# Query and uncertainty products of the second stage: from four fp32 products to twelve fp16 ones each, and behind the last Q

## The chip, the cores and the metric

The kernel runs on one core of a Trainium2 chip. The metric is the device time of one execution in microseconds (us). A core has TensorE (matrix products into the PSUM banks), VectorE, ScalarE and GpSimd (element-wise work), and queues that start DMA transfers. Each engine works through its own instructions in order; semaphores are the only ties between engines.

## The reference

x is 32 batches of 64 tokens with 512 features, 2048 tokens in all. First comes attention with a context:

```python
q = layernorm(x) @ Wq                    # 32 heads of 128
k, v = ctx @ Wk, ctx @ Wv                # 8 heads of 128; q and k are then rotated
logits = 30 * tanh(q k^T * 0.0884 / 30)  # masked, softmax over the 64 keys
x = x + (weights @ v) @ Wo
```

Then, on h = layernorm(x), the second stage:

```python
query = h @ Wq2.T                                   # 512 -> 64
scores = (query @ Wr.T) @ (aux_keys @ Wr.T).T / sqrt(48) + log_rel    # 128 slots
top 8 of scores; w = softmax of (query @ aux_keys.T / 8 + log_rel) over those 8
aux_out = (w @ aux_values) @ Wvd.T @ Wvu.T
learned = gelu(h @ Wu1.T + bu1) @ Wu2.T + bu2       # uncertainty, 512 -> 128 -> 1
u = clip(0.5 * norm_var(h) + 2.5 * sigmoid(learned), 0, 5)
gate = sigmoid(w1 * clip((u - 0.5) / 1.5, 0, 1) + bias)   # 0 below 0.05
x = x + h + gate * aux_out
```

`h @ Wq2.T` is called query here and `h @ Wu1.T` uncertainty; these two products are what the change is about.

## The kernel before

The tokens are four groups of 512, and each group is four tiles of 128. The work is 32 bodies, n = 0 to 31, one for each pair of a key head and a group. The large products are fp16 in three passes: each operand is split into a high fp16 part and a low one (what the high part leaves), and high x high, high x low and low x high are added up in a PSUM bank (`products` over `PASSES`, L371 to L377). ScalarE makes the high parts (`q_high`, `p_high`, `a_high`, `v_high`), GpSimd the low parts of q and of the probabilities (`q_low`, `p_low`), VectorE those of the attention output, of k and of v (`a_low`, `k_low`, `v_low`).

Every engine's order is written out by hand. On TensorE, body n does: the scores of n; then for h = 0 to 3 the product Q(h) of the next body m = n + 1 and the output product O(h) of body n - 1, with the row sums after h = 0 and 1; K of the next body between Q(3) and O(3); at the end `values(n,0)`, V of the next body and `values(n,1)`. VectorE rotates every Q and K out of its PSUM bank (`rotate_q`, `rotate_k`), adds every O to the residual (`add_output`) and takes the reciprocals of the row sums (`inverse_sum`). Each reciprocal goes to DRAM and back, spread over the partitions, by three transfers of the SP queue (`spread`, L328 to L337); GpSimd then makes the probabilities, ScalarE their high part and GpSimd their low part.

The second stage of a group starts when its attention is complete. Groups 0 and 1 have it woven into bodies: 27 and 29 carry the first half (`first`), 28 and 30 the second (`second`). Group 2 lies in the last body, 31, and group 3 in the tail behind it. Body 25 sets up the weights: products rk and av, their copies on ScalarE, and av2 in `set_up_last`. In the first half, for group g:

- VectorE: `open_statistics`, `open_variance`, `open_normalise` (xn, L1410).
- TensorE: `hidden` transposes xn into two PSUM banks (L570), chunks 0 and 1 behind the sums of h = 1, chunks 2 and 3 behind Q(2).
- ScalarE: `hidden_copy` takes each chunk to SBUF as fp32 (L895), into the space of the context tiles `cT`.
- TensorE, behind O(2): `query` and `uncertainty`, each four fp32 products of 128 x 512 over the chunks; behind Q(3): `routed_query` (L587), `slot_logits` (L593), K, `routes` (L601), O(3).
- ScalarE: `query_copy` (L899), `uncertainty_copy` (L903), `routed_copy`, `uncertainty_square`, ahead of `q_high(3)`.
- VectorE, behind the rotation of Q(3): `logits` (L1431), `routing_scores` (L1436), `gelu_argument` (L1421), then `rotate_k` and `add_output(3)`; later `gelu`, `choose`, `keep_chosen`, `shift`.

TensorE's first `values` waits for `logits` and `routing_scores`, since they read the two banks that it writes.

ScalarE's queue in a first-half body, between the exponentials and `q_high(3)`, is (L963 to L1005): `q_high(0)`; copies 0, 1; `p_high(n,0)`; `q_high(1)`; copies 2, 3; `p_high(n,1)`; `q_high(2)`; query, uncertainty and routed copies; `q_high(3)`.

In the tail VectorE copies chunks 0 and 1 of group 3 and ScalarE 2 and 3 (L1580, L1066), and the query products wait for each chunk by itself (L758 to L766). In the trace the names of tiles that share space stand for one another: `cT` is also the transposed hidden state, `xT` the second stage's weights and scores, `c_raw` the uncertainty z, `w_raw` the query copy.

## Time and profile before

| | us |
|---|---|
| median of three runs | 1114.1 |
| the three runs | 1112.87, 1114.1, 1114.65 |
| the profiled execution, its own time | 1115.54 |
| its span in the trace | 1113.7 |
| TensorE busy | 1070.3 |
| VectorE busy | 875.7 |
| ScalarE busy | 386.7 |
| GpSimd busy | 461.6 |

The rows below come from the one profiled execution, whose own time is 1.8 us above its span and 1.4 us above the median. Times in the timeline are counted from the span's start. A matmul record's end is modelled and overlaps the next one by some 0.1 to 0.2 us, so lengths on TensorE are best read from start to start. An fp32 product leaves two records.

### The profile page before, as it was taken

How to read it: one execution, taken by the hardware profiler on the slowest of the kernel's cores; microseconds unless marked ns; L12 is line 12 of the kernel's file. 1: busy time of each engine (PE TensorE's matmuls, PEld its weight loads, DVE VectorE, ACT ScalarE, POOL GpSimd, SP SyncE). 2: the span in 40 equal slices, each digit the busy share in tenths (PEclk: the TensorE clock that was granted, in tenths of full speed). 3: DMA queues.
4: the chain of work that ended last, by engine and by line, in shares of the span. 5: the costliest groups of instructions: out<-in, count | busy, mean ns of one | idle time of the engine just before them, and what ended most of it. 6: DMA issues, size and time to landing. Idle time of an engine off the chain costs nothing.

```text
span 1113.7 us, 18610 instructions
## 1 busy us (share of the span) xinstructions
PE 1070.3 (96%) x7512; PEld 564.7 (51%) x7512; DVE 875.7 (79%) x1298; ACT 386.7 (35%) x665; POOL 461.6 (41%) x377
## 2 busy tenths in 40 slices
PE   8988999999999999999999999999999999999886
PEld 6554555455555555555544555555454454454443
DVE  6978887877788878878777778788768767768587
ACT  4555322233333333333232333333323323332324
POOL 4664444443433344443444333344434333433415
PEclk9989999999999999999999999999999999999998
DMA  9101201111111211111111111111200000000004
GB/s 371 48 18 55 67 23 41 44 44 44 44 42 36 67 34 44 44 43 31 33 44 44 44 44 43 35 44 63 79 20 21 20 1 20 20 2 20 20 1 151
DMA packets 45860, 53.13 MB, mean 48 GB/s; under 512 B 3792, under 2 KB 37200, under 8 KB 45136
## 3 DMA queue, kind: packets, MB, share of 16 engines
q1 hardware_dynamic: 44336, 49.65, 13.6%
q10 hardware_dynamic: 1440, 2.30, 0.6%
q8 instruction: 59, 0.97, 0.4%
q14 instruction: 25, 0.20, 0.1%
HBM read 47.48 MB, written 4.46 MB: 47 GB/s over the span
## 4 chain that ended last, share of the span: by engine, by line
PE 75%; DVE 17%; ACT 2%; issue 2%; POOL 2%; DMA 1%; ACTq 0%; DVEq 0%; SPq 0%
PE proj_ps L374 37%; PE out_ps L374 25%; PE pv_ps L445 4%; DVE rot_s L1279 4%; PE score_ps L423 3%; PE score_ps L431 2%; DVE rot_c L1276 2%; DVE rot_c L1284 2%; PE pv_ps L374 1%; DVE attn L1245 1%; DVE xn L1410 1%; DVE rden_c L1318 1%; DMA m_u<-mask_t_dram 1%; DVE bn L1394 1%; DVE x_res L1338 1%
## 5 line engine op out<-in xcount | busy, mean ns | idle before, releaser
L374 PE MATMUL out_ps<-w,attn 128*128 128x512 f16 x1536 | 352.7, 380 | 0.2 <-DVE w L1245 0.2
L374 PE MATMUL proj_ps<-xT,w 128*128 128x512 f16 x1524 | 350.6, 380 | 2.0 <-DVE rden L1279 1.1
L374 PEld LDWEIGHTS out_ps<-w,attn 128*128 128x128 f16 x1536 | 150.0, 98 | 183.0 <-issue 5.1
L374 PEld LDWEIGHTS proj_ps<-xT,w 128*128 128x128 f16 x1524 | 141.8, 98 | 178.4 <-issue 19.9
L1122 POOL TENSOR_TENSOR qT<-rot_c,qT 128x512 f16<-128x512 f32 x128 | 149.0, 1164 | 154.9 <-ACT qT L823 154.9
L1276 DVE TENSOR_TENSOR rot_c<-proj_ps,cos_q 128x512 f32<-128x512 f32 x128 | 87.7, 685 | 148.0 <-PE proj_ps L374 147.8
L1168 POOL TENSOR_TENSOR e<-e,mask 128x512 f32<-128x512 f32 x64 | 80.8, 1284 | 238.0 <-ACT e L947 238.0
L1279 DVE TENSOR_TENSOR rot_s<-proj_ps,sin_q 64x512 f32<-64x512 f32 x256 | 176.1, 688 | 3.4
L839 ACT CAST prob<-e 128x512 f16<-128x512 f32 x64 | 39.5, 618 | 350.1 <-POOL e L1173 350.1
L1173 POOL TENSOR_TENSOR e<-e,rden 128x512 f32<-128x512 f32 x64 | 81.1, 1267 | 187.0 <-DMA rden<-rden_d 187.0
L1284 DVE TENSOR_TENSOR rot_c<-rot_c,rot_s 128x512 f32<-128x512 f32 x155 | 138.7, 895 | 5.4
L823 ACT CAST qT<-rot_c 128x512 f16<-128x512 f32 x128 | 78.8, 616 | 164.1 <-DVE rot_c L1284 161.7
L1245 DVE SCALAR_TENSOR_TENSOR attn<-pv_ps,attn 128x512 f16<-128x512 f32 x128 | 82.2, 684 | 26.3 <-ACT attn L845 25.1
L1338 DVE SCALAR_TENSOR_TENSOR x_res<-out_ps,x_res 128x512 f32<-128x512 f32 x128 | 87.4, 683 | 12.4 <-PE out_ps L374 12.1
L374 PE MATMUL proj_ps<-w,cT 128*128 128x128 f16 x1536 | 93.2, 221 | 0.0
L374 PEld LDWEIGHTS proj_ps<-w,cT 128*128 128x128 f16 x1536 | 87.9, 99 | 6.8 <-issue 6.7
L1177 POOL TENSOR_TENSOR prob<-e,prob 128x512 f16<-128x512 f32 x64 | 84.9, 1326 | 3.2 <-ACT prob L839 3.2
L374 PE MATMUL proj_ps<-cT,w 128*128 128x512 f16 x372 | 85.4, 379 | 0.0
L845 ACT ACTIVATE attn<-pv_ps 128x512 f16<-128x512 f32 x128 | 69.2, 592 | 45.2 <-PE pv_ps L445 45.2
L445 PE MATMUL pv_ps<-prob,v 64*128 64x256 f16 x768 | 54.3, 275 | 13.1 <-DVE xT L1271 6.1
L1318 DVE RECIPROCAL rden_c<-score_ps 128x128 f32<-128x128 f32 x64 | 60.6, 947 | 0.0
L374 PEld LDWEIGHTS proj_ps<-cT,w 128*128 128x128 f16 x372 | 36.2, 98 | 43.4
(210 smaller groups left out, 914.8 us busy)
## 6 DMA issues: line engine op xcount, KB each, us to landing
w_raw<-weights_dram SPq DMA_DIRECT2D x28, 640.0 KB, 3.9
rden<-rden_d SPq DMA_DIRECT2D x128, 128.0 KB, 2.9
x_res<-x_dram SPq DMA_DIRECT2D x3, 1024.0 KB, 18.0
out_dram<-x_res SPq DMA_DIRECT2D x12, 256.0 KB, 2.0
w<-weights_dram SPq DMA_DIRECT2D x2, 640.0 KB, 12.6
cT<-ctx_t_dram SPq DMA_DIRECT2D x4, 256.0 KB, 5.3
x_res<-x_dram ACTq DMA_DIRECT2D x4, 256.0 KB, 5.5
cT<-ctx_t_dram SPq DMA_DIRECT2D x1, 1024.0 KB, 13.6
```

The lines of the kernel that those rows point to most:

```text
L374: last = nc.tensor.matmul(out_ap, a, b, start=i == 0, stop=i == len(terms) - 1)
L445: last = nc.tensor.matmul(pv_ps[j][:, cols], v[rows, a, 2 * f + pp, :], prob[rows, b, f, cols], start=i == 0, stop=i == 2)
L823: nc.scalar.copy(qT[:, 0, h, :], rot_c[:, h % 2, :]).then_inc(q_hi, 1)
L1122: nc.gpsimd.tensor_tensor(qT[:, 1, h, :], rot_c[:, h % 2, :], qT[:, 0, h, :], ALU.subtract).then_inc(q_lo, 1)
L1168: nc.gpsimd.tensor_tensor(by_batch(e[:, f, :]), by_batch(e[:, f, :]), over_batches(mask01[:, :]), ALU.mult).then_inc(masked, 1)
L1173: nc.gpsimd.tensor_tensor(e[:, f, :], e[:, f, :], rden[:, f, :], ALU.mult).then_inc(probs, 1)
L1177: nc.gpsimd.tensor_tensor(prob[:, 1, f, :], e[:, f, :], prob[:, 0, f, :], ALU.subtract).then_inc(p_lo, 1)
L1245: return nc.vector.scalar_tensor_tensor(out=dst, in0=src, scalar=scale, in1=hi, op0=ALU.mult, op1=ALU.subtract)
L1276: nc.vector.tensor_tensor(by_batch(pair[0]), by_batch(bank[:, :]), over_batches(cos), ALU.mult)
L1279: last = nc.vector.tensor_tensor(by_batch(pair[1][to, :]), by_batch(bank[of, :]), over_batches(sin[of, :]), ALU.mult)
L1284: return nc.vector.tensor_tensor(pair[0], pair[0], pair[1], ALU.add)
L1338: nc.vector.scalar_tensor_tensor(out=tile, in0=out_ps[p % 2][:, :], scalar=1.0 / (A_SCALE * W_SCALE), in1=tile, op0=ALU.mult, op1=ALU.add) ...
```

## The change

- The hidden state is kept as two fp16 parts. `hidden_copy` on ScalarE now writes the high part as fp16 for every chunk, in the tail too; a new `hidden_low` on VectorE reads the same PSUM bank, subtracts the high part and writes the low one. The transposes of chunks 2 and 3 wait for `hidden_low` of chunks 0 and 1.
- The weights of query and uncertainty, 768 columns, are split once in body 25 after scaling by 16: the high part on ScalarE behind `q_high(1)` and ahead of the copies of rk and av, the low part on VectorE at the body's end ahead of `split_w_lo`. `query_copy` and `uncertainty_copy` divide by 16.
- Query and uncertainty become 12 fp16 products each. In bodies 27 and 29 they move from behind O(2) to behind Q(3). `slot_logits`, with the wait for z, moves behind K.
- ScalarE's queue: copies 2 and 3 move ahead of `p_high(n,0)` and `q_high(1)`; the query, uncertainty and routed copies move behind `q_high(3)`.
- VectorE's queue: `hidden_low` of chunks 0, 1 behind the rotation of Q(1) and ahead of `add_output(1)`, of chunks 2, 3 behind that of Q(2); `rotate_k` moves ahead of `logits`, `routing_scores` and `gelu_argument`. In the last body the two pairs stand behind `inverse_sum` 0 and 1.
- In the tail VectorE does the four lows and no copies.

```diff
...
 P_SCALE = 2.0**10
+FFN_SCALE = 2.0**4
 A_SCALE = 2.0**4
...
         fw, choice = spare[0], spare[1]
-        hT = aux = spare[NG:]
+        aux = spare[NG:]
         at = F_STAY + (-F_STAY) % 16
...
         SHARED = range(1, TILES - TPG)
+        fw16 = sb("fw16", [P, 2, F_LR], F16)
         top = sb("top", [P, TPG, TOPK])
...
             "h_bn", "h_mv", "h_veps", "h_pow", "h_ok", "h_sq", "h_res", "h_var"))
-        hT_dve = sem("hT_dve")
+        hT_lo, fw_hi, fw_lo = sem("hT_lo"), sem("fw_hi"), sem("fw_lo")
         (hT_ps, query_ps, unc_ps, rq_ps, logit_ps, route_ps, learned_ps, wT_ps, aux_ps) = map(sem, (
...
                     if c >= 2:
-                        pe.wait_ge(hT_ok, KC * g + c - 1)
+                        pe.wait_ge(hT_lo, KC * g + c - 1)
                     for p in range(TPG):
...

-            def query(g, bank):
-                pe.wait_ge(hT_ok, KC * (g + 1))
-                products(bank[0:BOT, :], [
-                    (fw[:, F_Q + c * BOT:F_Q + (c + 1) * BOT], hT[g][:, c * GROUP:(c + 1) * GROUP])
-                    for c in range(KC)]).then_inc(query_ps, 1)
+            def hT(g, part, c):
+                return xt(cT, g, part, c)
+            def query(g, bank, free=KC):
+                terms = [(a, b, c) for a, b in ((0, 0), (1, 0), (0, 1)) for c in range(KC)]
+                pe.wait_ge(fw_lo, 1)
+                pe.wait_ge(hT_lo, KC * g + free)
+                for i, (a, b, c) in enumerate(terms):
+                    if i < KC:
+                        pe.wait_ge(hT_ok, KC * g + c + 1)
+                    if b == 1:
+                        pe.wait_ge(hT_lo, KC * g + c + 1)
+                    last = nc.tensor.matmul(bank[0:BOT, :], fw16[:, a, F_Q + c * BOT:F_Q + (c + 1) * BOT], hT(g, b, c),
+                                            start=i == 0, stop=i == len(terms) - 1)
+                last.then_inc(query_ps, 1)

...
                 products(bank[:, :], [
-                    (fw[:, F_U1 + c * UNC:F_U1 + (c + 1) * UNC], hT[g][:, c * GROUP:(c + 1) * GROUP])
-                    for c in range(KC)]).then_inc(unc_ps, 1)
+                    (fw16[:, a, F_U1 + c * UNC:F_U1 + (c + 1) * UNC], hT(g, b, c))
+                    for c in range(KC) for a, b in PASSES]).then_inc(unc_ps, 1)

...
                         if first is not None:
+                            query(first, pv_ps[0])
+                            uncertainty(first, pv_ps[1])
                             routed_query(first, pv_ps[0])
-                            pe.wait_ge(z_ok, first + 1)
-                            slot_logits(first, pv_ps[1])

...
                         if first is not None:
+                            pe.wait_ge(z_ok, first + 1)
+                            slot_logits(first, pv_ps[1])
                             routes(first, pv_ps)
...
                         hidden(first, pv_ps, (0, 1))
-                    if h == 2 and first is not None:
-                        query(first, pv_ps[0])
-                        uncertainty(first, pv_ps[1])
                 if first is not None:
...
                         last.then_inc(hT_ps, 1)
-            for c in range(KC):
-
-                if c < KC // 2:
-                    pe.wait_ge(hT_dve, c + 1)
-                else:
-                    pe.wait_ge(hT_ok, KC * g + c - KC // 2 + 1)
-                last = nc.tensor.matmul(pv_ps[0][0:BOT, :], fw[:, F_Q + c * BOT:F_Q + (c + 1) * BOT],
-                                        hT[g][:, c * GROUP:(c + 1) * GROUP], start=c == 0, stop=c == KC - 1)
-            last.then_inc(query_ps, 1)
+            query(g, pv_ps[0], 1)
             pe.wait_ge(ones_ok, 1)
...
                     act.wait_ge(hT_ps, KC * g + c + 1)
-                    nc.scalar.copy(hT[g][:, c * GROUP:(c + 1) * GROUP], banks[c % 2][:, :]).then_inc(hT_ok, 1)
+                    at = 2 * PART * g + c * GROUP
+                    nc.scalar.copy(cT[:, at:at + GROUP], banks[c % len(banks)][:, :]).then_inc(hT_ok, 1)

...
                 act.wait_ge(query_ps, g + 1)
-                nc.scalar.copy(queryT, bank[0:BOT, :]).then_inc(query_ok, 1)
+                nc.scalar.activation(queryT, bank[0:BOT, :], ACT.Copy, scale=1.0 / FFN_SCALE).then_inc(query_ok, 1)

...
                 act.wait_ge(unc_ps, g + 1)
-                nc.scalar.activation(z, bank[:, :], ACT.Identity, bias=fw[:, F_B1:F_B1 + 1]).then_inc(z_ok, 1)
+                nc.scalar.activation(z, bank[:, :], ACT.Identity, bias=fw[:, F_B1:F_B1 + 1],
+                                     scale=1.0 / FFN_SCALE).then_inc(z_ok, 1)

...
                     hidden_copy(first, pv_ps, (0, 1))
+                    hidden_copy(first, pv_ps, (2, 3))
                 if ln != 2:
...
                 if n == FFN_SETUP:
+                    act.wait_ge(ffn_in, 32)
+                    nc.scalar.activation(fw16[:, 0, :], fw[:, 0:F_LR], ACT.Copy, scale=FFN_SCALE).then_inc(fw_hi, 1)
                     act.wait_ge(rk_ps, 1)
...
                     nc.scalar.copy(avT, pv_ps[1][0:VB, 0:SLOTS]).then_inc(av_ok, 1)
-                if first is not None:
-                    hidden_copy(first, pv_ps, (2, 3))
                 if ln is None:
...
                     nc.scalar.copy(av2, pv_ps[0][:, :]).then_inc(av2_ok, 1)
+                if second is not None:
+                    values_copy(second, pv_ps, (0, 1))
+                if ln == NG - 1:
+                    p_high(n, 1)
+                q_high(m, 3)
                 if first is not None:
...
                     uncertainty_square(first)
-                if second is not None:
-                    values_copy(second, pv_ps, (0, 1))
-                if ln == NG - 1:
-                    p_high(n, 1)
-                q_high(m, 3)
                 if ln == 2:
...
             nc.scalar.activation(log_var[:, :], hvar[:, :], ACT.Ln, bias=1.0).then_inc(lv_ok, 1)
-            for c in range(KC // 2, KC):
-                act.wait_ge(hT_ps, KC * g + c + 1)
-                nc.scalar.copy(hT[g][:, c * GROUP:(c + 1) * GROUP], late_hidden[c][:, :]).then_inc(hT_ok, 1)
+            hidden_copy(g, late_hidden, range(KC))
             gelu_function(g - 1)
...

+            def hidden_low(g, banks, chunks):
+                for c in chunks:
+                    dve.wait_ge(hT_ok, KC * g + c + 1)
+                    at = 2 * PART * g + c * GROUP
+                    nc.vector.tensor_tensor(cT[:, at + PART:at + PART + GROUP], banks[c % len(banks)][:, :],
+                                            cT[:, at:at + GROUP], ALU.subtract).then_inc(hT_lo, 1)
             def gelu_argument(g):
...
                         xt_low(ln, (0, 1))
+                    if h in (1, 2) and first is not None:
+                        hidden_low(first, pv_ps, (0, 1) if h == 1 else (2, 3))
                     if h == QPK - 1:
...
                             xt_low(ln, (0, 1))
+                        if n > 0:
+                            rotate_k(m)
                         if first is not None:
...
                             gelu_argument(first)
-                        if n > 0:
-                            rotate_k(m)
                         if ln == NG - 1:
...
                     nc.vector.tensor_scalar(half_b2[:, :], fw[:, F_S + 2:F_S + 3], 0.5, None, ALU.mult).then_inc(half_ok, 1)
+                    dve.wait_ge(fw_hi, 1)
+                    minus(fw16[:, 1, :], fw[:, 0:F_LR], FFN_SCALE, fw16[:, 0, :]).then_inc(fw_lo, 1)
                     split_w_lo(KV_HEADS * CHUNKS - 1, w_raw[:, :], late=1)
...
             inverse_sum(n, 0)
+            hidden_low(g, proj_ps, (0, 1))
             add_output(n - 1, 1)
             inverse_sum(n, 1)
+            hidden_low(g, proj_ps, (2, 3))
             add_output(n - 1, 2)
...
             open_normalise(g)
-            for c in range(KC // 2):
-                dve.wait_ge(hT_ps, KC * g + c + 1)
-                nc.vector.tensor_copy(hT[g][:, c * GROUP:(c + 1) * GROUP], late_hidden[c][:, :]).then_inc(hT_dve, 1)
+            hidden_low(g, late_hidden, range(KC))
```

## Rows read from the trace of the kernel before

**Rows 1.** The page, busy time and the chain that ended last, by engine.

```profile
PE 1070.3 (96%) x7512; PEld 564.7 (51%) x7512; DVE 875.7 (79%) x1298; ACT 386.7 (35%) x665; POOL 461.6 (41%) x377
...
PE 75%; DVE 17%; ACT 2%; issue 2%; POOL 2%; DMA 1%; ACTq 0%; DVEq 0%; SPq 0%
```

**Rows 2.** The chain in order of time: start, us, what.

```profile
852.47 5.18 PE proj_ps L374 x24
```

**Rows 3.** Timeline of TensorE in body 27: start, us, instruction, [idle before, releaser].

```profile
880.71 1.04 PE L570 MATMUL pv_ps<-consts_sb,xn 128*128 128x128 f32 x8
881.59 2.75 PE L374 MATMUL out_ps<-w,attn 128*128 128x512 f16 x12
886.21 7.28 PE L374 MATMUL pv_ps<-cT,xT 128*64 128x512 f32 x16 [1.87 <-ACT cT L895]
893.32 2.75 PE L374 MATMUL proj_ps<-xT,w 128*128 128x512 f16 x12
...
901.86 2.76 PE L374 MATMUL out_ps<-w,attn 128*128 128x512 f16 x12
...
909.12 0.83 PE L445 MATMUL pv_ps<-prob,v 64*128 64x256 f16 x12 [0.95 <-DVE attn L1245]
```

**Rows 4.** Timeline of ScalarE in body 27.

```profile
885.09 1.07 ACT L895 COPY cT<-pv_ps 128x512 f32<-128x512 f32 x2
```

**Rows 5.** Timeline of VectorE in body 27.

```profile
876.44 0.95 DVE L1318 RECIPROCAL rden_c<-score_ps 128x128 f32<-128x128 f32 x1
...
879.99 0.68 DVE L1338 SCALAR_TENSOR_TENSOR x_res<-out_ps,x_res 128x512 f32<-128x512 f32 x1
...
896.11 0.69 DVE L1276 TENSOR_TENSOR rot_c<-proj_ps,cos_q 128x512 f32<-128x512 f32 x1 [10.95 <-PE proj_ps L374]
...
898.85 0.68 DVE L1431 SCALAR_TENSOR_TENSOR xT<-pv_ps,xT 128x512 f32<-128x512 f32 x1
```

**Rows 6.** Timeline of GpSimd in body 27.

```profile
882.74 1.27 POOL L1173 TENSOR_TENSOR e<-e,rden 128x512 f32<-128x512 f32 x1 [7.68 <-DMA rden<-rden_d]
...
892.23 4.51 POOL L1187 TENSOR_TENSOR x_res<-x_res,xn 128x2048 f32<-128x2048 f32 x1
```

**Rows 7.** Line 1271 (`xt_low`): count, duration min/median/max in ns, first and last start.

```profile
L1271 DVE TENSOR_TENSOR xT<-pv_ps,xT x10: 674/680/692, 19.1 to 98.9; 128x512 f16<-128x512 f32 x10
```

**Rows 8.** Timelines of bodies 24 to 26: ScalarE, VectorE, TensorE, in this order.

```profile
801.99 0.85 ACT L790 ACTIVATE w<-w_raw 128x768 f16<-128x768 f32 x1
...
817.45 0.25 ACT L976 COPY xT<-pv_ps 48x128 f32<-48x128 f32 x1
...
802.98 0.95 DVE L1245 SCALAR_TENSOR_TENSOR w<-w_raw,w 128x768 f16<-128x768 f32 x1
...
836.87 1.49 DVE L1245 SCALAR_TENSOR_TENSOR w<-w_raw,w 128x1280 f16<-128x1280 f32 x1 [0.19 <-ACT w L790]
...
818.17 1.12 PE L561 MATMUL pv_ps<-cT,xT 32*128 32x512 f32 x2
...
838.42 2.76 PE L374 MATMUL out_ps<-w,attn 128*128 128x512 f16 x12 [0.23 <-DVE w L1245]
```

**Rows 9.** Timelines of the last body: TensorE, then VectorE.

```profile
1054.13 0.83 PE L445 MATMUL pv_ps<-prob,v 64*128 64x256 f16 x12
...
1052.61 1.29 DVE L1245 SCALAR_TENSOR_TENSOR attn<-pv_ps,attn 128x512 f16<-128x512 f32 x2 [4.62 <-ACT attn L845]
```

**Rows 10.** Timelines of the tail: TensorE, then VectorE.

```profile
1078.95 5.23 PE L764 MATMUL pv_ps<-cT,xT 128*64 128x512 f32 x8 [4.53 <-DVE cT L1582]
...
1084.83 0.95 PE L609 MATMUL score_ps<-xT,c_raw 128*128 128x1 f32 x8
...
1073.81 4.49 DVE L1416 TENSOR_TENSOR hvar<-hvar,rstd 128x4 f32<-128x4 f32 x1
...
1081.62 0.68 DVE L1426 SCALAR_TENSOR_TENSOR c_raw<-c_raw 128x512 f32<-128x512 f32 x1
```

**Rows 11.** A stretch of the tail: its us, TensorE's busy time, granted clock, DMA share, GB/s.

```profile
1081.00:1082.00 1.00, 1.00 (x2) 0.50 0.00 0
```

## The prediction, as it was written before the result was known

> **What bounds the kernel now.** I read the page first: TensorE is busy 96% of the span and stands for 75% of the chain that ended last, VectorE for 17% [rows 1]. So an edit is worth what it takes out of TensorE's queue, unless another engine then makes TensorE wait. The chain in order of time gives the pace of fp16 products of 512 columns: 24 in 5.18 us, 0.216 each [rows 2]. Then the timeline of body 27, the first of two (27 and 29) that carry first-half work, engine by engine [rows 3 to 6]; then the set-up bodies [rows 8], the last body [rows 9] and the tail [rows 10, 11].
>
> What body 27 shows: behind O(2), started at 881.59, TensorE stands 1.87 us until the last `hidden_copy`. Query and uncertainty, 8 fp32 products in 16 records, then take 7.28 us (0.91 a product), 7.11 to the start of the last Q at 893.32. Before the second `values` it stands 0.95 us for `a_low` [rows 3]. The copies of chunks 2 and 3 run only at 885.09 [rows 4], because ScalarE's queue has `p_high(n,0)` and `q_high(1)` ahead of them, and these follow GpSimd's product at 882.74, which waited for the denominators' DMA [rows 6]. VectorE is idle 10.95 us up to the last Q [rows 5].
>
> **The products.** Eight fp32 products become 24 fp16 ones, 5.18 us: 1.93 less than 7.11 per group, 2.1 less by the records. For groups 0 and 1 this lies on TensorE's path: -1.95 each.
>
> **The stall ahead of them.** `hidden_copy(2,3)` now stands ahead of `p_high` and starts with its transposes, which began at 880.71 [rows 3]. The new wait is on VectorE. `hidden_low` subtracts an SBUF tile from a PSUM bank into fp16; that form took 0.68 us [rows 7], and I count 1.3 for a pair. The first pair goes at 879.99, where `add_output` was [rows 5]: c0 done 880.67, c1 881.3. Chunk 2's transposes are thus not held, chunk 3's by perhaps 0.1. `add_output(1)` and the reciprocal behind it move 1.2 back, and so does the rotation of Q2; it ends near 885.4, the second pair of lows near 886.7. Meanwhile TensorE runs O(2) from 881.7 to 884.3 and the last Q to 886.9. So query finds its lows done with 0.2 us to spare, and the 1.87 us stall is gone. If the pair is late, the cost is that lateness alone, at most the pair's 1.3 us.
>
> The low parts cost VectorE 2.6 us per body; what hides them is its idle 10.95 us. At one point a rule of the chip bears on this price. The row: an operation on 4 columns took VectorE 4.49 us from 1073.81 [rows 10], beside GpSimd's 2048-column addition, which takes 4.51 [rows 6]; the form of `hidden_low` never took over 0.692 [rows 7]. The Trainium skill (GPSIMD Engine Reference, Specifications) says that GpSimd's SBUF interfaces are shared with VectorE, with contention for VectorE instructions in a two-port mode or with two SBUF inputs. By that `hidden_low`, with its one SBUF input, stays at 0.68, and the trace agrees; were it held as the small operation was, for one 1.27 us GpSimd product each time, the four could lengthen a body by up to 5 us, and nothing would be left of the gain.
>
> **Behind the last Q.** On the new clock query runs from 886.9 to 889.5, uncertainty to 892.1; `routed_query` then needs `query_copy`. That copy is now behind `p_high(n,1)`, `q_high(2)` and `q_high(3)` on ScalarE. The first reciprocal began at 876.44 and took 0.95, and GpSimd's product began at 882.74, 5.35 after its end [rows 5, 6]. The second reciprocal now ends near 882.75, so its product starts at 888.1 and ends at 889.4. With about 0.55 per operation of ScalarE (1.07 for two in a row [rows 4]) p_high is done at 889.9, q_high(2) at 890.5, q_high(3) (its rotation ends near 890.0) at 891.1, query_copy at 891.6. TensorE wants it at 892.1: no wait, 0.5 to spare. From the last Q's start to O(3) were 8.54 us [rows 3], 5.9 without Q, of which K is 2.6: now rq, K, slot logits and routes run to 898.0, O(3) to 900.6. K's rotation now precedes `logits` and `routing_scores`. A rotation takes 2.74 (896.11 to 898.85 [rows 5]); K's product ends near 895.7, its rotation at 898.5, or 899.0 if a subtraction of GpSimd's is in its way, the two scores at 899.8 to 900.3. TensorE needs them at 900.6: no wait.
>
> **The second stall.** The 0.95 us came from VectorE doing scores, gelu argument and K's rotation in a row after the routes. K's rotation now starts 2.2 us before the routes end, so `a_low(n,0)` ends near 903.3; the second `values` is reached at 904.3 (900.6 and the 3.7 that lay between O(3)'s end and the stall). That stall goes too; the other end is that all 0.95 stays. After it all offsets into body 28 are the old ones.
>
> Per body: -1.95 - 1.87 - 0.95 + 0.1 = -4.7. Two bodies: **-9.4**.
>
> **Set-up.** ScalarE gets the high split of 768 columns ahead of the copies of rk and av; such a split took 0.85 us. The copies began at 817.45 and TensorE's `set_up_last` at 818.17, directly behind Q; with both ready near 818.6 it stands 0.45. VectorE gets the low split, 0.95 by its row, ahead of `split_w_lo`, behind which O(0) of body 26 already stood 0.23; 0.19 of it falls into VectorE's own wait for ScalarE there, and about 0.1 into the overlap of operations in a row; 0.65 is paid [rows 8]. Together **+1.1**, between 0 (both hidden after all) and 1.8 (both in full).
>
> **Last body, group 2.** Query shrinks by 1.05, but `values(n,1)` behind it, which started at 1054.13, needs `a_low(n,0)`: 1052.61 and 1.29, 1053.90 [rows 9]. Gain **-0.2**. The uncertainty product behind the last O gains 1 us and then TensorE waits for VectorE's normalisation anyway: nothing. The lows there lie where VectorE waits for O products: nothing, at most 0.7 if one meets an `add_output`.
>
> **Tail, group 3.** The 4.49 us operation ends at 1078.3 and copies follow. Query started at 1078.95, after 4.53 us without work, and took 5.23 [rows 10]; the granted clock was 0.50, that is 1.2 GHz, still from 1081 to 1082 [rows 11]. Four fp32 products take 3.64 at full clock (half of 7.28); 1.6 more means that some 3.2 us ran at half. Now ScalarE copies all four chunks and VectorE takes the lows: c0 high at 1079.1, low 1079.8, so query starts 0.85 later. With 3.2 us at half clock again, 7.4 products run at 0.43 and 4.6 at 0.22: 4.2 us, end 1084.0 against 1084.2 before. All at full clock it is 1082.4, all at half 1085.0. On VectorE the chain to `gelu` (old end 1082.3) moves 2.1 back to 1084.4; `learned_part`, which needs it, stood at 1084.83 [rows 10]. So I take **0**, between -0.4 and +1.0. The uncertainty product shrinks by 1 us, but VectorE's choice of slots, not it, leads to the end: nothing.
>
> Sum: -9.4 + 1.1 - 0.2 = -8.5; with the records' 2.1 for the products, -8.8; I take **-8.7**. The profiled execution took 1115.54 for a span of 1113.7, so it would come to 1106.8; the median before is 1114.1, 1.4 lower, and gives **1105.4**.
>
> **Rivals.** (a) The stalls are moved, not removed: query waits for the lows, or `routed_query` for its copy, as long as before. Then only products count: -3.9 + 1.1 - 0.2 = -3.0, 1111.1; with half the stalls back 1108.3. For it: four queues meet there, with margins of 0.2 and 0.5 us. Against: none is over its mark in the walk. (b) The tail loses: half clock throughout query and late lows, +1.0: 1106.4. (c) Slower: the second reciprocal stands behind two lows, and its DMA, `p_high(n,1)`, the two `q_high` and `query_copy` are one chain that ends at `routed_query`. It decides from 0.5 us of lateness on; then each us costs one in both bodies. From -8.7 to +2.5, 1116.6, takes 5.6 a body, so the chain 6.1 late, a round trip of 11.4 where 5.35 was seen. Nothing in the rows is so late. (d) Set-up hidden, nothing lost at chunk 3: -10.0, 1104.1; with the tail's best 1103.7.
>
> **Chances.** Forecast 0.60, b 0.12, d 0.08, a (from half the stalls to all) 0.15, still weaker gains 0.03, c 0.02. A difference of 0.2%, 2.2 us, is about what a measurement can tell from none. Faster 0.93, same 0.04, slower 0.03. Range 1103.0 to 1109.5: from below d, since the stalls' and products' sizes are each known to some tenths, into a.
>
> **What would show it.** Group 0's 24 products in 5.2 us directly behind the last Q; from O(2)'s start to the second `values` 22.7 to 22.9 us instead of 27.53, with no stall over 0.3; 0.4 us of stall at `set_up_last`, 0.9 at O(0) of body 26; in the tail, query's end within 0.5 us of before, counted from the 4.49 us operation. Wrong if query, `routed_query` or the first `values` waits over 0.5 us in bodies 27 and 29, if the lows take more than 0.7 each, or if the clock falls there.

## The result, and the profile after

The changed kernel took 1106.8 us (median of 5 runs, 1105.7 to 1109.5); the kernel before, run beside it, took 1114.3 us (5 runs, 1112.9 to 1117.1). The ratio is 0.9932, with a 95% interval of 0.9915 to 0.995: faster by 0.7%. The forecast was 1105.4 in a range of 1103.0 to 1109.5. The profiled execution of the changed kernel took 1108.1 for a span of 1106.3 (forecast for it: 1106.8), against 1115.54 and 1113.7.

The row of busy times on the page of the changed kernel, beside [rows 1]:

```profile
PE 1063.7 (96%) x7544; PEld 563.5 (51%) x7544; DVE 879.3 (79%) x1313; ACT 388.4 (35%) x668; POOL 464.4 (42%) x377
```

TensorE is still the bound. Timeline of TensorE in body 27 of the changed kernel (start, us, instruction); it answers to [rows 3]:

```profile
882.11 1.16 PE L572 MATMUL pv_ps<-consts_sb,xn 128*128 128x128 f32 x8
883.10 2.75 PE L376 MATMUL out_ps<-w,attn 128*128 128x512 f16 x12
885.69 2.75 PE L376 MATMUL proj_ps<-xT,w 128*128 128x512 f16 x12
888.38 2.78 PE L588 MATMUL pv_ps<-cT,fw 128*64 128x512 f16 x12
891.09 2.76 PE L376 MATMUL pv_ps<-cT,fw 128*128 128x512 f16 x12
893.78 1.05 PE L600 MATMUL pv_ps<-w_raw,xT 64*48 64x512 f32 x2
...
899.44 2.76 PE L376 MATMUL out_ps<-w,attn 128*128 128x512 f16 x12
...
905.69 0.83 PE L447 MATMUL pv_ps<-prob,v 64*128 64x256 f16 x12
```

No row has a bracket: TensorE waits for nothing. Query stands directly behind the last Q, and from the start of O(2) to the second `values` it is 905.69 - 883.10 = 22.59 us, where before it was 27.53. The chain of waits shows the same from the other end. The kernel before (start, us, what), then the changed one, in this stretch:

```profile
883.52 1.05 DVE rot_c L1284
884.57 0.61 ACT qT L823
885.18 0.98 ACT cT L895 x2
...
886.21 7.28 PE pv_ps L374 x16
```

```profile
883.27 2.59 PE out_ps L376 x12
...
891.15 2.70 PE pv_ps L376 x12
```

Before, the chain leaves TensorE for VectorE's rotation and ScalarE's `q_high` and copies; after, it stays on TensorE through O(2), the last Q, query and uncertainty. VectorE and ScalarE of the changed kernel there, beside [rows 4, 5]:

```profile
881.27 1.28 DVE L1428 TENSOR_TENSOR cT<-pv_ps,cT 128x512 f16<-128x512 f32 x2
...
886.61 1.28 DVE L1428 TENSOR_TENSOR cT<-pv_ps,cT 128x512 f16<-128x512 f32 x2
...
897.57 0.69 DVE L1281 TENSOR_TENSOR rot_c<-proj_ps,consts_sb 128x512 f32<-128x512 f32 x1 [6.26 <-PE proj_ps L376]
```

```profile
882.77 1.12 ACT L900 CAST cT<-pv_ps 128x512 f16<-128x512 f32 x2 [2.52 <-PE pv_ps L572]
...
892.11 0.59 ACT L904 ACTIVATE w_raw<-pv_ps 64x512 f32<-64x512 f32 x1
```

The four lows took the 2.6 us that were counted, out of VectorE's idle time. Its longest wait was 10.95 us ahead of the last Q's rotation; now it is 6.26 us ahead of K's. Over the whole body VectorE is idle for 8.5 us where it was 15.3.

**Where the time went, stage by stage.** The stages are read from TensorE's timeline, from the 24-product `scores` of one body to those of the next:

| stage, us | before | after | difference |
|---|---|---|---|
| to the scores of body 25 | 800.44 | 800.51 | +0.07 |
| body 25 | 33.56 | 34.20 | +0.64 |
| body 26 | 30.48 | 31.06 | +0.58 |
| body 27 | 45.40 | 40.67 | -4.73 |
| body 28 | 37.55 | 37.59 | +0.04 |
| body 29 | 45.39 | 40.67 | -4.72 |
| body 30 | 37.70 | 37.82 | +0.12 |
| scores of body 31 to the 4.49 us operation | 43.29 | 43.43 | +0.14 |
| to the second `learned_part` of the tail (group 2) | 11.02 | 11.01 | -0.01 |
| to the end | 28.87 | 29.34 | +0.47 |

They sum to -7.4, the difference of the spans. In the experiments below these stages are compared rather than whole times: what lies ahead of body 25 is the same work in all kernels but the last one, and ends anywhere from 796.0 to 801.1 us, so one execution's total can't show a difference of 1 us. Bodies 26, 27 and 29 repeat to 0.05 between kernels with the same work in them. Body 28 took 37.5 to 37.7 us and body 30 37.5 to 38.1, but once each 38.4 and 38.6, so the differences in their rows say nothing.

### The profile page after: what moved, and what is told of

The parts are those of the page before. It is cut to its first block, busy times and chain, and to the rows that moved or that the text cites. A ratio compares the mean times of both kernels' runs of the same rounds, so it can differ in the third digit from the quotient of the medians.

```text
span 1106.3 us, 18696 instructions
## 1 busy us (share of the span) xinstructions
PE 1063.7 (96%) x7544; PEld 563.5 (51%) x7544; DVE 879.3 (79%) x1313; ACT 388.4 (35%) x668; POOL 464.4 (42%) x377
## 4 chain that ended last, share of the span: by engine, by line
PE 77%; DVE 14%; DMA 2%; issue 2%; ACT 2%; POOL 2%; ACTq 0%; SPq 0%; DVEq 0%
PE proj_ps L376 38%; PE out_ps L376 25%; PE pv_ps L447 4%; PE score_ps L425 4%; DVE rot_s L1284 3%; PE score_ps L433 2%; DVE rot_c L1281 1%; DVE rot_c L1289 1%; DMA rden<-rden_d 1%; DVE attn L1250 1%; PE pv_ps L588 1%; DVE rden_c L1323 1%; DMA m_u<-mask_t_dram 1%; DVE xT L1276 1%; DMA rden_d<-rden_c 1%
## 5 line engine op out<-in xcount | busy, mean ns | idle before, releaser
L1289 DVE TENSOR_TENSOR rot_c<-rot_c,rot_s 128x512 f32<-128x512 f32 x155 | 134.5, 867 | 5.4
```

Source lines behind the costliest of these rows:

```text
L1289: return nc.vector.tensor_tensor(pair[0], pair[0], pair[1], ALU.add)
```

## The experiments

**The order alone, and the passes alone.** The first keeps fp32 products and `hidden_copy` into fp32, and takes only the new order on TensorE, ScalarE and VectorE; the second is the changed kernel with the old order.

```diff
 # the order alone: in the last quarter of the body
+                            query(first, pv_ps[0])          # still fp32
+                            uncertainty(first, pv_ps[1])
                             routed_query(first, pv_ps[0])
-                            pe.wait_ge(z_ok, first + 1)
-                            slot_logits(first, pv_ps[1])
...
 # the passes alone: these lines the other way round, query behind O(2)
```

> The kernel before with the new order alone: the eight fp32 products behind the last Q, the copies of chunks 2 and 3 ahead of p_high, the query copies behind q_high(3), K's rotation ahead of the scores; no fp16 parts, no lows, no split of the weights. Theory (the two stalls and the products are separate terms): both stalls go, 1.87 + 0.95 us in each of bodies 27 and 29, the products keep 7.1 us, set-up and tail are as before: -5.6 us against the kernel before, scores to scores of body 27 42.6 us instead of 45.4. Rival (the stalls are a matter of the fp32 products' length or come back at routed_query or at the first values): less than -3 us.

> The kernel after with the old order: fp16 passes, lows and the set-up split stay, but query and uncertainty stand behind O(2), copies 2 and 3 behind q_high(1), K's rotation behind the scores. Theory: query now waits for copy and low of chunk 3 in a row, about 0.8 us longer than the 1.87 us of before, the 0.95 us stall stays, the products give -1.95, set-up +1.3, last body and tail +0.5: together -0.5 us, that is the time before, 1113.7. Rival (the products alone carry the gain): -2.1 x 2 or more, under 1110.

Order alone: 1108.5 us, ratio 0.9943 (0.9928 to 0.9957). Passes alone: 1116.2, ratio 1.0008 (0.9992 to 1.0024), no gain at all. TensorE in body 27 of the order alone, then in bodies 27 and 29 of the passes alone, and for the latter the windows (us, TensorE busy, granted clock, DMA share, GB/s):

```profile
887.55 7.28 PE L374 MATMUL pv_ps<-cT,xT 128*64 128x512 f32 x16
894.76 1.06 PE L587 MATMUL pv_ps<-w_raw,xT 64*48 64x512 f32 x2
```

```profile
889.63 4.44 PE L588 MATMUL pv_ps<-cT,fw 128*64 128x512 f16 x12 [2.49 <-issue]
...
973.23 2.75 PE L588 MATMUL pv_ps<-cT,fw 128*64 128x512 f16 x12 [2.40 <-issue]
```

```profile
889.63:892.00 2.37, 2.37 (x8) 0.67 0.07 20
892.00:894.00 2.00, 2.00 (x7) 0.54 0.00 0
...
973.23:975.20 1.97, 1.97 (x10) 1.00 0.09 26
```

The order alone brings bodies 27 and 29 to 42.25 us each, -3.15; the passes on top of it to 40.67, -1.58 more. The passes in the old place gain 1.06 in body 29 (44.33) and lose 0.70 in body 27 (46.10), and with the price of set-up and tail (below) nothing is left of them in the whole time. There the copies are late as before, the lows come behind them, and query waits 2.49 and 2.40 us instead of 1.87 (some 2.7 was expected), and the 0.95 us ahead of the second `values` stays. The two stalls are nearly equal, and yet the products behind the first take 4.44 us and those behind the second 2.75: the granted clock is 0.67 and 0.54 in the one, half clock for most of it, and 1.00 in the other. That difference of 1.7 us is the clock's, and not the passes'.

**Which part of the order removes the first stall.** `hidden_copy` of chunks 2 and 3 goes back behind `p_high` and `q_high(1)`; query stays behind the last Q.

```diff
                     hidden_copy(first, pv_ps, (0, 1))
-                    hidden_copy(first, pv_ps, (2, 3))
...
+                if first is not None:
+                    hidden_copy(first, pv_ps, (2, 3))
                 if ln is None:
                     p_high(n, 1)
```

> The kernel after with ScalarE's copies of chunks 2 and 3 back behind p_high(n,0) and q_high(1); all else new. Theory (the place behind the last Q alone hides copy and low): the copies end about 1 us later, the lows end 0.2 us later, still ahead of query; body 27 as in the kernel after within 0.3 us, no stall at query over 0.2. Rival (it was the queue order on ScalarE that removed the 1.87 us): a stall of 1 us or more at query in both bodies, +2 to +4 us.

1106.9 us for one execution; bodies 27 and 29 both 40.67, just as in the changed kernel. ScalarE, VectorE and TensorE:

```profile
885.02 1.06 ACT L900 CAST cT<-pv_ps 128x512 f16<-128x512 f32 x2
```

```profile
885.63 1.29 DVE L1429 TENSOR_TENSOR cT<-pv_ps,cT 128x512 f16<-128x512 f32 x2 [0.26 <-ACT cT L900]
```

```profile
887.05 2.78 PE L588 MATMUL pv_ps<-cT,fw 128*64 128x512 f16 x12
```

The copies start where they started before the change [rows 4], the lows end at 886.92, and query has no bracket. So the place behind the last Q is enough; the earlier copies bring nothing that the end sees.

**Which part removes the second stall.** VectorE's rotation of K goes back behind `logits`, `routing_scores` and `gelu_argument`.

```diff
-                        if n > 0:
-                            rotate_k(m)
                         if first is not None:
                             logits(first, pv_ps[1])
                             routing_scores(first, pv_ps)
                             gelu_argument(first)
+                        if n > 0:
+                            rotate_k(m)
```

> The kernel after with K's rotation back behind logits, routing_scores and gelu_argument on VectorE. Theory (the second stall came from K's rotation being last in that row): a_low(n,0) ends 0.4 to 0.9 us after the second values could start, a stall of 0.4 to 0.9 us there in both bodies, +0.8 to +1.9 us in all. Rival (moving slot_logits behind K was what removed it): no stall, the time of the kernel after.

```profile
907.52 0.83 PE L447 MATMUL pv_ps<-prob,v 64*128 64x256 f16 x12 [0.95 <-DVE attn L1250]
```

The stall is back with its old 0.95 us, a little over what was expected, and both bodies take 41.69, +1.02. This one line of the change is worth 1 us a body.

**How much room the lows have.** Each low is done twice, the first time into a spare tile, so each pair ends later. Nothing is left out.

```diff
...
+                        for c in (0, 1) if h == 1 else (2, 3):
+                            dve.wait_ge(hT_ok, KC * first + c + 1)
+                            at = 2 * PART * first + c * GROUP
+                            nc.vector.tensor_tensor(again[:, c, :], pv_ps[c % 2][:, :],
+                                                    cT[:, at:at + GROUP], ALU.subtract)
                         hidden_low(first, pv_ps, (0, 1) if h == 1 else (2, 3))
```

> The kernel after with every hidden_low of bodies 27 and 29 done twice on VectorE (the first into a tile that nobody reads). Theory (the lows are hidden with a margin of 0.5 us and no more): chunk 2's transposes wait about 1 us for the first pair, the recipient of the second pair is query, which waits 0.7 to 1.0 us; body 27 from scores to scores 42.5 to 42.7 instead of 40.67, +4 us in all. Rival (VectorE's idle 6.3 us behind the last Q covers them): under +1 us per body. Rival (the chain of the second reciprocal, its DMA, p_high and query_copy breaks first): the wait stands at routed_query.

```profile
882.45 1.17 PE L573 MATMUL pv_ps<-consts_sb,xn 128*128 128x128 f32 x8 [1.12 <-DVE cT L1429]
883.46 2.75 PE L377 MATMUL out_ps<-w,attn 128*128 128x512 f16 x12
...
889.90 2.75 PE L589 MATMUL pv_ps<-cT,fw 128*64 128x512 f16 x12 [1.10 <-issue]
```

1112.3 us for a span of 1110.5, +4.2 against the changed kernel; bodies 27 and 29 take 43.00, +2.33 each, 0.3 more than expected. Both places wait. At the first the room is none: in the changed kernel the low of chunk 0 ends at 881.95 and the transposes of chunk 2 start at 882.11, 0.16 behind it; here the low ends at 882.31 and they start 0.14 behind it. At the second, counted from O(2)'s start, the lows end at 6.33 instead of 4.79 and query starts at 6.44 instead of 5.28: 1.54 later in, 1.16 out, so the room was 0.38 us. `routed_query` and the second `values` wait for nothing even here: what lies behind query moves with it. The four extra subtractions took 0.68 each (1.28 a pair, as they overlap), though two of them ran beside GpSimd's work.

**The set-up.** The high split goes behind the three small copies, the low split into body 26 behind a reciprocal.

```diff
-                    nc.scalar.activation(fw16[:, 0, :], fw[:, 0:F_LR], ACT.Copy, scale=FFN_SCALE).then_inc(fw_hi, 1)
                     act.wait_ge(rk_ps, 1)
...
                     nc.scalar.copy(av2, pv_ps[0][:, :]).then_inc(av2_ok, 1)
+                    nc.scalar.activation(fw16[:, 0, :], fw[:, 0:F_LR], ACT.Copy, scale=FFN_SCALE).then_inc(fw_hi, 1)
...
                         inverse_sum(n, h)
+                    if h == 0 and n == FFN_SETUP + 1:
+                        dve.wait_ge(fw_hi, 1)
+                        minus(fw16[:, 1, :], fw[:, 0:F_LR], FFN_SCALE, fw16[:, 0, :]).then_inc(fw_lo, 1)
```

> The kernel after with the weights' split moved: the high part on ScalarE behind the copy of av2 in body 25, the low part on VectorE in body 26 behind the first reciprocal, where it waits for TensorE. Theory (the split costs only by its place in two queues): the stall at set_up_last goes, that at O(0) of body 26 falls from 0.81 to about 0.23, all later stages as they were: -1.3 us, scores of body 27 at the old 864.5. Rival (VectorE has no room in body 26 either): a new stall in body 26 of 0.5 us or more.

The changed kernel, TensorE and VectorE, beside [rows 8]; then the moved set-up:

```profile
818.91 1.09 PE L563 MATMUL pv_ps<-cT,xT 32*128 32x512 f32 x2 [0.71 <-ACT xT L987]
...
839.72 2.76 PE L376 MATMUL out_ps<-w,attn 128*128 128x512 f16 x12 [0.81 <-DVE w L1250]
```

```profile
837.31 0.95 DVE L1250 SCALAR_TENSOR_TENSOR fw<-xT,fw 128x768 f16<-128x768 f32 x1
```

```profile
833.85 2.76 PE L376 MATMUL out_ps<-w,attn 128*128 128x512 f16 x12 [0.23 <-DVE w L1250]
```

```profile
838.27 1.31 DVE L1250 SCALAR_TENSOR_TENSOR fw<-xT,fw 128x768 f16<-128x768 f32 x1
```

The 0.71 us stall is gone (`set_up_last` has no bracket any more), the 0.81 is the 0.23 of before again, and body 26 takes 30.48 as before the change: the set-up's price was 0.71 + 0.58 = 1.3 us at these two places, and it can be had back. The theory's other half, all later stages as they were, missed in one place. In the last body, which the edit doesn't touch, O(1) took 4.71 us instead of 4.22 behind the same 2.26 us of idleness, and that stage 44.65 instead of 43.43; the clock there comes up again below.

The low split itself took 1.31 instead of 0.95: GpSimd's 1.16 us product from 837.61 ran beside its start. The Trainium skill (GPSIMD Engine Reference, Specifications) names VectorE instructions with two SBUF inputs among those that contend with GpSimd. This one reads two SBUF tiles and was longer by 0.36 us. The lows of body 27, which read one bank of PSUM and one tile, kept 0.68 to 0.69 beside a GpSimd operation (886.49 to 887.72); row and rule agree.

**The tail: the fourth pass.** The last stage was 0.47 us longer, and there the two products of `slot_values` stand after an idle stretch of 3.90 us, which was 3.17 before. The theory was that the shorter uncertainty product lengthened the idle stretch, and this let the clock fall. A fourth pass (low by low) in the last uncertainty product fills it.

```diff
...
-            uncertainty(g, late_unc)
+            uncertainty(g, late_unc, (*PASSES, (1, 1)))
```

> The kernel after with a fourth pass (low x low) in group 3's uncertainty product, 4 products of 0.22 us more. The tail from the first learned_part to the span's end took 28.87 us in the kernel before and 29.34 after. Theory (the shorter product leaves TensorE idle longer ahead of slot_values 2 and 3, 3.90 us instead of 3.17, so it restarts at half clock and its results come late): idle near 3.0, the two products back at 1.5 us instead of 2.08, the tail 28.9, so 0.4 us less with more work. Rival (the 0.47 us come from elsewhere, the copies or VectorE): the tail stays at 29.3 or grows.

TensorE in the changed kernel, then with the fourth pass:

```profile
1090.71 2.08 PE L640 MATMUL proj_ps<-xT 128*128 128x512 f32 x2 [3.90 <-ACT cT L941]
```

```profile
1085.81 2.08 PE L640 MATMUL proj_ps<-xT 128*128 128x512 f32 x2 [3.23 <-ACT cT L941]
```

The idle stretch is 3.23 us as wanted, and the pair still takes 2.08; the stage is 29.34. With the order alone, whose tail is that of the kernel before, the pair took 1.54 behind only 1.47 us of idleness, and the stage 29.02. The length of the idle stretch alone does not decide it: that theory falls.

**The tail: idle products in that stretch.** 14 products without use stand ahead of the last `slot_values`. An idle product here is one on a tile of ones into a bank that nobody reads.

```diff
-            slot_values(g - 1, proj_ps, (2, 3))
+            slot_values(g - 1, proj_ps, (2,))
+            pe.wait_ge(learned_ok, g)
+            keep_warm(14, third_unc)
+            slot_values(g - 1, proj_ps, (3,))
```

> The kernel after with 14 idle products in the 3.9 us gap between slot_values 2 and 3 of group 2 in the tail. The fourth pass of e5 did not bring the 0.47 us back, and there the last product still took 2.08 us for a pair at half clock. Theory (the clock falls in the gap): the last slot_values product and learned_part run at full clock, 1.1 and 0.95 us instead of 2.08 and 1.71 for their stretches, learned is there before gate's chain needs it, and the tail from the first learned_part falls from 29.34 to 28.9 us. Rival (the fall comes a set time behind the last rise whatever fills the gap, as in e7, where it came in the middle of busy products): the idle products themselves run at half clock, overrun the gap, and the tail grows by 1 us or more.

The changed kernel's window over the pair, then the filled one's timeline and window:

```profile
1090.71:1092.58 1.87, 1.87 (x2) 0.50 0.00 0
```

```profile
1090.18 1.12 PE L640 MATMUL proj_ps<-xT 128*128 128x512 f32 x2 [0.78 <-ACT cT L944]
```

```profile
1090.10:1092.10 2.00, 1.91 (x10) 1.00 0.00 0
```

The pair takes 1.12 us at full clock and the stage 28.89, -0.45. So the 0.47 us was the clock of the last few products, half in the changed kernel and 0.76 on average in the kernel before (its pair took 1.47). The pair still starts 13.77 us behind the first `learned_part` of the tail, as in the changed kernel and the kernel before (13.75 in both), so what lies ahead of it is not what cost the time. Why the clock was half after 3.90 and 3.23 us of idleness, and only partly so after 3.17 and 1.47, no run tells.

**Idle products ahead of the tail's query, and in the last body.** 20 of them ahead of the last query; in another kernel 8 ahead of the first transposes of the last body, where TensorE stands 2.27 us.

```diff
 # ahead of the tail's query
+            keep_warm(20, late_unc)
             query(g, pv_ps[0], 1)
...
 # in the last body
+            pe.wait_ge(a_lo, 2 * n)
+            keep_warm(8, pv_ps[0])
             hidden(g, proj_ps, (0, 1))
             project_o(n - 1, here, 1)
```

> The kernel after with 20 idle products (ones, 128 columns, a free bank, nobody reads them) between the last transposes and group 3's query. Theory (the clock costs the query 1.7 us, but VectorE's gelu is next to end): the clock stays at 1.00, query 2.7 us instead of 4.3, and from the start of VectorE's 4.49 us operation to learned_part 10.55 us instead of 11.01, since gelu ends then: -0.45 us. Rival (query is what leads): -1.6 us. Rival (idle products delay the query): query starts later than 6.04 us after that operation's start.

> The kernel after with 8 such idle products in the last body, in the 2.27 us in which TensorE waits for the normalised tiles ahead of its first transposes. Theory (the wait lets the clock fall to half, and O(1) behind it pays): O(1) 2.8 us instead of 4.22, the clock 1.00 through it, and as output sum 1, the second reciprocal, its DMA and the second values follow from it, the stretch from scores(31) to VectorE's 4.49 us operation falls from 43.43 to about 42.0: -1.4 us. Rival (VectorE or the DMA is ahead of O(1) there): less than -0.5.

First the changed kernel, last body and tail (beside [rows 9, 10]); then the tail with 20 idle products, its timeline and a window; then the kernel with 8 in the last body, likewise:

```profile
1031.26 4.22 PE L376 MATMUL out_ps<-w,attn 128*128 128x512 f16 x12
...
1046.26 0.83 PE L447 MATMUL pv_ps<-prob,v 64*128 64x256 f16 x12 [0.75 <-DVE attn L1250]
...
1071.99 4.32 PE L588 MATMUL pv_ps<-cT,fw 128*64 128x512 f16 x12 [5.43 <-DVE cT L1428]
```

```profile
1069.23 2.82 PE L588 MATMUL pv_ps<-cT,fw 128*64 128x512 f16 x12 [0.99 <-DVE cT L1429]
...
1073.19 0.66 PE L630 MATMUL proj_ps<-consts_sb,xT 128*128 128x128 f32 x4 [0.82 <-DVE xT L1492]
...
1079.47 4.27 PE L376 MATMUL score_ps<-cT,fw 128*128 128x512 f16 x12
```

```profile
1075.76:1083.60 7.84, 7.84 (x30) 0.57 0.24 92
```

```profile
1028.91 2.75 PE L376 MATMUL out_ps<-w,attn 128*128 128x512 f16 x12
...
1068.45 5.12 PE L588 MATMUL pv_ps<-cT,fw 128*64 128x512 f16 x12 [5.42 <-DVE cT L1430]
```

```profile
1076.50:1083.90 7.40, 7.40 (x27) 0.54 0.25 95
```

The filled places run at full clock. O(1) of the last body takes 2.75 us instead of 4.22, and the stage around it is 1.45 shorter (41.98). The tail's query takes 2.82 instead of 4.32, but of these 1.5 us the stage up to `learned_part` keeps only 0.39 (10.62): as the theory had it, VectorE is next to end, and TensorE now waits 0.82 us for it.

Half clock came elsewhere in both kernels, in work without a gap. Idle products aren't needed for that: with the order alone, whose tail has none, the late uncertainty product took 5.40 us where the kernel before took 3.70 (granted clock 0.67 from 1082.7 to 1087.9). With the tail filled, 7.84 us behind `learned_part` go at 0.57 and the late uncertainty product takes 4.27 instead of 2.76. That cost the end nothing: it only fills the idle stretch ahead of the last pair (1.15 us instead of 3.90), and the last stage is 29.31. With the last body filled, 7.40 us go at 0.54, although nothing filled the 5.42 us of idleness ahead of query, and the last stage is 29.17. The tail's query, though, takes 5.12 there and its stage 0.80 more (11.81). That the 8 idle products cause this is not shown. The kernel below that has the same 8 shows 4.18 and 10.85, and the eight kernels with neither place filled show 4.08 to 4.63 and 10.76 to 11.32. From the last scores to the end the changed kernel took 83.78 us, the one with the last body filled 82.96 and the one with the tail filled 83.49.

**Putting together what helped.** One kernel has the moved set-up and the 8 idle products of the last body; the other has these, the 20 and the 14 of the tail, and 9 ahead of the second `values` of body 24, where TensorE stands 2.60 us.

```diff
 # the second kernel, beside the edits shown above
                 project_v(m, there, g)
+                if n == GROUP_MAJOR:
+                    pe.wait_ge(k_read, m + 1)
+                    keep_warm(9, proj_ps[0])
                 values(n, 1)
```

> The kernel after with the set-up split moved (e6) and the 8 idle products in the last body (e8). Theory (stage by stage the two add up): -1.3 and -1.45, 1104.0 us by the median against 1106.8 of the kernel after, ratio to the kernel before 0.991. Rival (the clock's fall only moves on to a later stage): -1.3 alone, 1105.5.

> As e11, with idle products too ahead of group 3's query (e7), in the gap of e10 and in body 24's 2.6 us stall ahead of the second values. Theory (each gap filled is worth what it showed alone): -0.4, -0.4 and -0.9 more, 1102.3 us, ratio 0.9895. Rival (half clock comes back inside busy stretches, so filling gaps gains nothing in the end): no better than e11.

Set-up moved and last body filled: 1104.9 us (6 runs, 1104.5 to 1107.6), ratio 0.9916 (0.9895 to 0.9937). All gaps filled: 1106.4 (6 runs, 1103.9 to 1108.1), ratio 0.992 (0.9897 to 0.9944). The intervals overlap each other's and the changed kernel's 0.9915 to 0.995, so the whole times don't tell the three apart; by the stages the first keeps both gains, body 26 with 30.48 and the stage from the last scores with 41.80, and nothing in its tail takes them back: from the last scores to the end it took 82.02 us for 83.78. Its body 30 took 38.55. The second kernel was no better than the first, as its rival had it. Of all gaps filled, the tail's last 32 us show why more filling is no better. TensorE, the window over the stretch at half clock, and ScalarE's copy for the last pair:

```profile
1078.58 5.17 PE L376 MATMUL score_ps<-cT,fw 128*128 128x512 f16 x12
...
1086.62 3.29 PE L528 MATMUL score_ps<-ones_m 128*128 128x128 f32 x28
```

```profile
1073.10:1083.58 10.48, 10.48 (x32) 0.51 0.21 81
```

```profile
1086.42 0.57 ACT L950 COPY cT<-proj_ps 128x512 f32<-128x512 f32 x1
```

10.48 us go without a gap at half clock, and the stage from `learned_part` to the end takes 32.19 instead of 29.34. Most of these 2.85 us are the idle products' own. The half clock has used up the idle stretch in which the 14 lay when they were alone. The copy that the last pair needs ends at 1086.99, but the pair starts behind the 14, at 1089.74, 2.75 us later. With the tail's query filled and not this stretch, half clock came too, for 7.84 us, and the stage was 29.31.

The same pair of kernels shows what moves body 25 from run to run. The `scores` behind the second `values` of body 24, in the kernel with set-up and last body (after 2.52 us of idleness), and in the one with set-up alone (after 2.58):

```profile
798.62 2.77 PE L425 MATMUL score_ps<-qT,kT 128*64 128x256 f16 x24
```

```profile
796.74 1.50 PE L425 MATMUL score_ps<-qT,kT 128*64 128x256 f16 x24
```

The first ran at a granted clock of 0.54 (798.6 to 802.0) and its body took 34.15 us, the second at 1.00 and 32.68, as did the kernel with the gap filled (0.50 us left), where `scores` took 1.50 too. The clock falls there in some executions and not in others, with the same instructions.

## Why the prediction was right, and which of its sizes were off

- **The mechanism** was right: both stalls went, query runs directly behind the last Q, `routed_query` and the second `values` wait for nothing, and 22.59 us from O(2) to the second `values` is just under the 22.7 to 22.9 foretold. Bodies 27 and 29 gave -4.73 and -4.72 for -4.7.
- **That sum hides two terms that were off and cancel.** The products' term, -1.95, measured -1.7 by the prediction's own count from 7.11 (7.11 - 5.40): 24 products took 893.78 - 888.38 = 5.40 us, not 5.18. The rate of 0.216 was read from 24 records in a chain, and the blocks of 12 here follow each other at 2.70, 0.225 each. Removing the stalls brought 3.15 us with fp32 products, not the 2.82 of the two stalls: `slot_logits` and `routes`, now one behind the other, take 1.98 instead of 2.18, and where a stall stood O(2) and V had also ended 0.15 and 0.07 later than their usual pace (2.75 for 2.60, 2.85 for 2.78); the query product gave 0.10 of it back.
- **Chunk 3 late by 0.1** measured 0.22 (O(2) begins 17.33 us behind the scores of body 27, and 17.11 before). Half of it stands already at chunk 2, which the prediction had as not held: its transposes begin 16.34 us behind the scores, and 16.23 before. And the doubled lows show that this place has no room at all. The second pair had 0.38 us where the walk gave 0.2.
- **The step on ScalarE was not needed.** The prediction took the early `hidden_copy` for what removes the first stall. With the copies at their old time the stall is gone all the same; the place of query does it. `query_copy` ended at 892.70, 1.08 before `routed_query` started, where 0.5 was foretold. The chain in front of it went at the foretold pace: GpSimd's product began at 889.24, 5.22 behind the end of the second reciprocal, for 5.35 in the walk.
- **Set-up**: +1.1 foretold, 0.64 + 0.58 = +1.22 measured; the two stalls 0.71 and 0.81 for 0.45 and 0.9. The stall of 0.71 is a surer reading than the body's 0.64, as the clock alone moves body 25 by up to 1.5 us (32.68 and 34.15 above).
- **Last body**: -0.2 foretold, +0.14 measured. As foretold, the second `values` waits for `a_low`, now for 0.75 us. 0.22 of the miss is that `a_low` began 0.22 later, and this was left out: behind an idle stretch that the change left as it was (2.27 us, 2.26 before) the transposes and O(1), the same work in both kernels, took 5.26 us for 5.08, by the clock. Whether the change has a part in that isn't shown; in the other kernels without idle products there the two took 4.92 (order alone), 5.26 to 5.27 (seven kernels) and 6.37 us (set-up moved). The other 0.1 is the hand-over: TensorE starts 0.14 us behind the end of `a_low` (1046.12 to 1046.26), where the sum took none.
- **Tail**: 0 foretold. Up to `learned_part` it was -0.01; query took 4.32 us, 4.2 foretold, and ended 10.36 us behind the start of the 4.49 us operation, 10.37 before. That it agrees so closely is luck: this stage took 10.76 to 11.32 us in the kernels with the same tail, by query's clock. The last part cost +0.47, by the clock of its last products; the prediction said only that VectorE leads to the end there and did not price the clock.
- **The sum**: from -8.7 to -7.4 are 1.3 us: 0.12 set-up, 0.34 last body, 0.46 tail, 0.2 that was taken on top for the products by their records, which the rows did not bear out, and 0.18 in stages that no term priced (bodies 28 and 30 and the start, less 0.05 in bodies 27 and 29). The largest is TensorE's clock behind idle stretches, 0.47 in the tail and 0.22 in the last body.
- **The rivals.** That the stalls would only move (a) describes in part what happens in the old order: there the low parts lengthen the wait at query by 0.5 to 0.6 us, and the second stall stays. The tail's loss (b) came with half its size, but at another place and from another cause. The slow chain (c) didn't come.

## What to carry to other kernels

A split into high and low parts shortens a product but lengthens the road to it, by the copy, the subtraction and their places in two queues. Alone it gained 1.1 us in the body where the clock stayed full and lost 0.7 in the other, and the whole time didn't move; behind a block of independent work that hides this road it gained 1.6 us a body, and the move itself gave twice as much. Of the edits that make up such a move, try each alone: one line in VectorE's order was worth 1 us a body, another on ScalarE nothing. Where TensorE stands for some us, what follows has a clock that isn't known ahead; price it at both. Idle products give the full clock back in the place behind them, but the gain ends at the next engine in line (0.39 of 1.5 us in the tail). And they must lie in a gap that stays: when the gap closed, 14 of them held up the last pair of the tail by 2.75 us.

## What was unexpected of the hardware

- After stalls of nearly the same length the clock fell or didn't: half clock behind 2.49 us, full behind 2.40 (passes alone), half behind 2.52 and full behind 2.58 (body 24, two kernels). With the order alone it was 0.72 on average behind 1.47.
- Half clock also comes in the middle of unbroken work: 0.57 over 7.84 us and 0.51 over 10.48 us in kernels whose idle stretch ahead of query was filled, 0.54 over 7.40 us where it was not, and 0.67 over 5.20 us in the order alone, which has no idle products in its tail. What brings it on, no run shows.
- A VectorE operation on two SBUF tiles took 1.31 us beside a GpSimd operation and 0.95 without; the subtraction from a PSUM bank kept its 0.68 to 0.69.
